# A fused decoder layer on eight cores: scale tables moved in the transfer order, identity products at waits in the loop's end

**Trace summary.** How to read it: one execution, slowest core, us unless ns; L and a number is a source line. 1 busy time by engine, 2 the same in 40 slices (tenths; PEclk the granted TensorE clock), 3 DMA queues, 4 the chain that set the end, 5 groups by cost and what they waited for, 6 DMA issues and landing times.

```text
span 391.8 us, 7915 instructions; the slowest of 8 cores (380.9 to 391.8 us)
## 1 busy us (share of the span) xinstructions
PE 344.9 (88%) x2729; PEld 238.8 (61%) x2729; DVE 262.4 (67%) x609; ACT 200.2 (51%) x441; POOL 132.9 (34%) x128
## 2 busy tenths in 40 slices
PE   8880499877988989999999999999996879999984
PEld 4780265776877966777877878777752214256321
DVE  2591229785968977879788788698786667543322
ACT  3840435486686694596785875966940000211010
POOL 0420121663534732835556457356310100000000
PEclk9997599896998998999999999999997555799998
DMA  7935696296774999997989968969348000000000
GB/s 220 326 135 111 158 297 173 87 243 216 235 228 112 242 297 278 269 327 202 315 274 281 293 227 292 288 221 302 111 171 314 0 0 1 2 0 2 0 2 13
DMA packets 28074, 71.17 MB, mean 182 GB/s; under 512 B 5013, under 2 KB 5343, under 8 KB 27391
## 3 DMA queue, kind: packets, MB, share of 16 engines
q1 hardware_dynamic: 28035, 70.67, 60.1%
HBM read 70.33 MB, written 0.33 MB: 180 GB/s over the span
## 4 chain that ended last, share of the span: by engine, by line
PE 59%; issue 11%; ACT 5%; DVE 4%; POOLq 0%; POOL 0%; ACTq 0%; DVEq 0%
PE bank L904 9%; PE bank L113 9%; PE bank L122 7%; PE bank L115 7%; PE bank L114 7%; PE bank L881 6%; PE bank L866 2%; PE bank L929 2%; PE bank L961 2%; PE bank L867 2%; PE bank L973 1%; PE bank L859 1%; ACT v L1076 1%; ACT L1093 1%; PE bank L1004 1%
## 5 line engine op out<-in xcount | busy, mean ns | idle before, releaser
L129 DVE SCALAR_TENSOR_TENSOR v<-bank,first,v 128x256 f32<-128x256 f32 x192 | 91.9, 479 | 33.2 <-ACT v L1076 31.4
L1419 POOL TENSOR_TENSOR w_lo<-raw_w,w_hi 128x512 fp32r<-128x512 f32 x61 | 79.7, 1306 | 100.4 <-ACT w_hi L1071 100.4
L113 PE MATMUL bank<-x_hi,w_hi 128*128 128x260 f32 x256 | 79.7, 311 | 3.1 <-ACT w_hi L386 1.7
L115 PE MATMUL bank<-x_hi,w_lo 128*128 128x260 f32 x256 | 73.3, 286 | 0.0
L114 PE MATMUL bank<-x_lo,w_hi 128*128 128x260 f32 x256 | 73.1, 286 | 0.0
L113 PEld LDWEIGHTS bank<-x_hi,w_hi 128*128 128x128 f32 x256 | 49.1, 192 | 24.2 <-issue 15.8
L1076 ACT ACTIVATE v<-bank,first 128x256 f32<-128x256 f32 x62 | 34.7, 560 | 47.4 <-PE bank L115 47.4
L114 PEld LDWEIGHTS bank<-x_lo,w_hi 128*128 128x128 f32 x256 | 49.1, 192 | 0.0
L115 PEld LDWEIGHTS bank<-x_hi,w_lo 128*128 128x128 f32 x256 | 49.1, 192 | 0.0
L1071 ACT ACTIVATE w_hi<-raw_w 128x512 fp32r<-128x512 f32 x61 | 37.7, 618 | 0.9 <-DMA raw_w<-in_w_main 0.6
L122 PE MATMUL bank<-raw_w,late 128*64 128x128 f32 x512 | 37.1, 291 | 1.1 <-PEq L183 1.1
(11 more groups left out here) (221 smaller groups left out, 634.9 us busy)
## 6 DMA issues: line engine op xcount, KB each, us to landing
raw_w<-in_w_main SPq DMA_DIRECT2D x64, 512.0 KB, 7.2
m_raw_o<-in_w_out SPq DMA_DIRECT2D x54, 256.0 KB, 6.4
raw_w<-in_w_pair SPq DMA_DIRECT2D x8, 512.0 KB, 7.2
csb<-cs_rows SPq DMA_DIRECT2D x16, 256.0 KB, 6.5
m_w_dn<-in_q_dn SPq DMA_DIRECT2D x10, 256.0 KB, 7.1
raw_w<-in_w_out SPq DMA_DIRECT2D x5, 512.0 KB, 7.3
q_gu<-in_q_gu SPq DMA_DIRECT2D x4, 344.0 KB, 11.7
p_wk<-in_wk_t SPq DMA_DIRECT2D x1, 1024.0 KB, 10.5
```

Of the source, the lines that this page charges most:

```text
L113: nc.tensor.matmul(out, w_hi, x_hi, start=first, stop=False)
L115: return nc.tensor.matmul(out, w_lo, x_hi, start=False, stop=last)
L129: return nc.vector.scalar_tensor_tensor(out=v[:, 0:n], in0=pre[:, PAD - lag:PAD - lag + n], scalar=conv_w[:, col, TAPS - 1 - lag:TAPS - la ...
L1419: nc.gpsimd.tensor_tensor(w_lo[:, n % HALVES, :], raw_w[:, slot(n), HID:], w_hi[:, n % HALVES, :].bitcast(F32), ALU.subtract).then_inc(S[" ...
```

**Timings so far.**

| | us |
|---|---|
| median of 3 runs (lowest, highest) | 392.81 (392.43, 393.43) |
| profiled execution, time | 393.59 |
| its span on the slowest core (5) | 391.8 |
| spans of all cores | 380.9 to 391.8 |
| TensorE busy over the span | 344.9 (88%) |
| VectorE busy over the span | 262.4 (67%) |
| the four scale and zero-point loads, issued one after the other | 3.54 to 7.17 |
| VectorE on the splitting and the zero points, busy | 2.5, between 24.56 and 30.57 |
| the two first decay loads (`csb`), issued at | 60.95 |
| their first use on VectorE | 79.16 |

**Task.**

```python
x = layernorm(x + mamba2(x))           # in_proj (512 -> 18560), conv of 4 taps, silu, chunked scan, gate, out_proj
x = layernorm(x + cross_attention(x, ctx))   # rmsnorm(features) @ Wk + bk, rmsnorm, softmax, @ features
# the feed-forward layer: W = sc[g_idx] * (wq - (zq[g_idx] + 1)), 4-bit wq and zq unpacked
w_gu = dequant(qweight_gu, qzeros_gu, scales_gu, g_idx_gu)      # 512 x 2752
w_d = dequant(qweight_down, qzeros_down, scales_down, g_idx_down)   # 1376 x 512
x = layernorm(x + (silu(x @ gate) * (x @ up)) @ w_d)
```

**Modification.** In the prologue the four loads of scales and zero points move from behind the `scan` load to behind weight pairs 2 to 5 and the store of `cs_rows`; the splitting on VectorE moves from steps 2 to 4 to steps 7 to 10; the stores of the tables move behind the fourth and fifth main tile, and their reloads behind the seventh. In the main loop, TensorE gets 50 products of the identity with 256 columns in bf16, into a bank that is free by then, at five places: 10 in step 67, 7 and 5 in step 69, 6 each in steps 73 and 74, and 16 in step 75.

```diff
@@ prologue, sync @@
             load(scan, "scan", "scan")
-            sp.wait_ge(S["tab"], 3)
-            sp.dma_start(sc[0:rows_gu, 0:cols_gu], dram["sc_gu"]).then_inc(ld["tab"], 16)
-            ...
             for g in range(2, W_RING):
                 load_pair(g)
...
             sp.dma_start(dram["cs_rows"], cs[:, COLS - OWN:]).then_inc(S["rows_out"], 16)
-            sp.wait_ge(S["tab"], 8)
-            sp.dma_start(flat("t_gu", TAB, cols_gu), ...)
-            sp.dma_start(flat("t_dn", TAB, cols_dn), ...)
-            sp.wait_ge(S["zs"], PACK + 1)
-            sp.dma_start(flat("z_gu", 1, cols_gu), ...)
-            sp.dma_start(flat("z_dn", 1, cols_dn), ...)
+            sp.wait_ge(S["tab"], 3)
+            sp.dma_start(sc[0:rows_gu, 0:cols_gu], dram["sc_gu"]).then_inc(ld["tab"], 16)
+            sp.dma_start(sc[:, cols_gu:], dram["sc_dn"]).then_inc(ld["tab"], 16)
+            sp.dma_start(qz[0:rows_gu, 0:cols_gu // PACK], dram["qz_gu"]).then_inc(ld["tab"], 16)
+            sp.dma_start(qz[:, cols_gu // PACK:], dram["qz_dn"]).then_inc(ld["tab"], 16)
             load_pair(6)
...
-            sp.wait_ge(S["t_out"], 16 * 4)
-            for to, name in ((K["tab_gu"], "t_gu"), ...):
-                sp.dma_start(to, dram[name]).then_inc(K["ld_tab"], 16)
             load_pair(7)
...
             load_main(3)
+            sp.wait_ge(S["tab"], 8)
+            (stores of t_gu and t_dn)
             load_main(4)
             sp.dma_start(K["fn_row"][:], ...)
+            sp.wait_ge(S["zs"], PACK + 1)
+            (stores of z_gu and z_dn)
             (csb loads 0 and 1, main tiles 5 and 6)
+            sp.wait_ge(S["t_out"], 16 * 4)
+            (the four reloads)
             sp.dma_start(K["wq"][:], dram["wq_t"]).then_inc(K["ld_late"], 16)
@@ prologue, vector @@
-                if p in (2, 3):
-                    split_scales(2 * p - 4)
-                    split_scales(2 * p - 3)
-                if p == 3:
+                if p in (KEY_LAG + 2, KEY_LAG + 3):
+                    split_scales(2 * (p - KEY_LAG - 2))
+                    split_scales(2 * (p - KEY_LAG - 2) + 1)
+                if p == KEY_LAG + 4:
+                    split_scales(4)
+                if p == KEY_LAG + 5:
                     zero_points()
-                if p == 4:
-                    split_scales(4)
@@ main, tensor @@
+            def keep_clock(count):
+                ident = K["ident"][:].bitcast(BF16)
+                for _ in range(count):
+                    nc.tensor.matmul(banks[3][:, 0:2 * P], ident[:, 0:P], ident[:, 0:2 * P], start=True, stop=True)
+
             for p in range(STEPS):
                 (project_x)
+                if p == TILES + 3:
+                    keep_clock(10)
                 (transpose_x)
+                if p == TILES + 5:
+                    keep_clock(7)
                 (scan)
+                if p == TILES + 5:
+                    keep_clock(5)
                 ...
                 if p in GU_STEPS:
                     expand_up(GU_STEPS.index(p))
+                if p in (TILES + 9, TILES + 10, TILES + 11):
+                    keep_clock(6 if p < TILES + 11 else 16)
```

More of the change, by code:

```diff
@@ L198, in _ @@
             load(scan, "scan", "scan")
-            sp.wait_ge(S["tab"], 3)
-            sp.dma_start(sc[0:rows_gu, 0:cols_gu], dram["sc_gu"]).then_inc(ld["tab"], 16)
-            sp.dma_start(sc[:, cols_gu:], dram["sc_dn"]).then_inc(ld["tab"], 16)
-            sp.dma_start(qz[0:rows_gu, 0:cols_gu // PACK], dram["qz_gu"]).then_inc(ld["tab"], 16)
-            sp.dma_start(qz[:, cols_gu // PACK:], dram["qz_dn"]).then_inc(ld["tab"], 16)
             for g in range(2, W_RING):
@@ L210, in _ @@
             sp.dma_start(dram["cs_rows"], cs[:, COLS - OWN:]).then_inc(S["rows_out"], 16)
-            flat = lambda name, a, c: dram[name].rearrange("(a g) n -> a (g n)", a=a).rearrange("a (p c) -> p a c", c=c)
-            sp.wait_ge(S["tab"], 8)
-            sp.dma_start(flat("t_gu", TAB, cols_gu), parts_sc[0:rows_gu, :, 0:cols_gu]).then_inc(S["t_out"], 16)
-            sp.dma_start(flat("t_dn", TAB, cols_dn), parts_sc[:, :, cols_gu:]).then_inc(S["t_out"], 16)
-            sp.wait_ge(S["zs"], PACK + 1)
-            sp.dma_start(flat("z_gu", 1, cols_gu), zero[0:rows_gu, 0:cols_gu].unsqueeze(1)).then_inc(S["t_out"], 16)
-            sp.dma_start(flat("z_dn", 1, cols_dn), zero[:, cols_gu:].unsqueeze(1)).then_inc(S["t_out"], 16)
+            sp.wait_ge(S["tab"], 3)
[3 more added lines that the diff above has]
+            sp.dma_start(qz[:, cols_gu // PACK:], dram["qz_dn"]).then_inc(ld["tab"], 16)
             load_pair(6)
@@ L226, in _ @@
             load(group_gu, "group_gu", "idx")
-            sp.wait_ge(S["t_out"], 16 * 4)
-            for to, name in ((K["tab_gu"], "t_gu"), (K["tab_dn"][:], "t_dn"), (K["zs_gu"][:], "z_gu"), (K["sz_dn"][:], "z_dn")):
-                sp.dma_start(to, dram[name]).then_inc(K["ld_tab"], 16)
             load_pair(7)
@@ L243, in _ @@
             load_main(3)
+            flat = lambda name, a, c: dram[name].rearrange("(a g) n -> a (g n)", a=a).rearrange("a (p c) -> p a c", c=c)
+            sp.wait_ge(S["tab"], 8)
+            sp.dma_start(flat("t_gu", TAB, cols_gu), parts_sc[0:rows_gu, :, 0:cols_gu]).then_inc(S["t_out"], 16)
+            sp.dma_start(flat("t_dn", TAB, cols_dn), parts_sc[:, :, cols_gu:]).then_inc(S["t_out"], 16)
             load_main(4)
             sp.dma_start(K["fn_row"][:], dram["fn_w"].partition_broadcast(P)).then_inc(K["ld_fn"], 16)
+            sp.wait_ge(S["zs"], PACK + 1)
+            sp.dma_start(flat("z_gu", 1, cols_gu), zero[0:rows_gu, 0:cols_gu].unsqueeze(1)).then_inc(S["t_out"], 16)
+            sp.dma_start(flat("z_dn", 1, cols_dn), zero[:, cols_gu:].unsqueeze(1)).then_inc(S["t_out"], 16)
             sp.wait_ge(S["rows_out"], 16)
@@ L255, in _ @@
                     .then_inc(K["ld_w"][(n + GROUPS) % W_RING], 16)
+            sp.wait_ge(S["t_out"], 16 * 4)
+            for to, name in ((K["tab_gu"], "t_gu"), (K["tab_dn"][:], "t_dn"), (K["zs_gu"][:], "z_gu"), (K["sz_dn"][:], "z_dn")):
+                sp.dma_start(to, dram[name]).then_inc(K["ld_tab"], 16)
             sp.dma_start(K["wq"][:], dram["wq_t"]).then_inc(K["ld_late"], 16)
```

**Predicted.** It took the early part as bound by DMA queue order and the loop's end as slowed by a half clock, with a weight-bound middle unchanged: 392.8 - 10.5 - 6 = about 376 us, between 368 and 386.

**Effect.** The edit saved 3.0% of the run time.

The changed kernel took 381.23 us (median of 4 runs, 379.98 to 381.61) beside 392.85 us of the kernel before: a ratio of 0.9698, 95% interval 0.9672 to 0.9723. Measured again on another chip, with the kernel before beside it, the ratio was 0.9760 (0.9704 to 0.9815). Ratios, and the medians of the experiments, leave out runs in which the cores of one die were disturbed, which left too few for a ratio of the products alone in their first measurement (two of four runs) and of the tables in step 5 (one of four; all four times are given, and rows from a core of the undisturbed die).

The account below looks back on a forecast made before the run.

Parts of the forecast that it names:

- 10.5 us from the prologue: Prologue: net early gain of about 10.5 us from the new transfer order, after a 3 us charge for late table work.
- 6 us from the loop's end: Loop's end: identity products hold the clock, 28 us stretch falls to 21 or 22; 6 us counted in all.
- The hole in the prologue closes: Prologue: pair 6 issued 10.5 us earlier, some 3 us of TensorE's 13.77 us hole remain, first key product saves 3.1 us.
- The counter-charge of 3 us for the tables: Prologue: 2.5 us of table work moves where VectorE is dense, decay and wq loads stand behind it; 3 us charged.
- in which I had said that nothing changes: Main loop, the weight-bound middle: no change in time claimed.
- The clock at the loop's end holds: Loop's end: products fill the waits through which the clock fell, TensorE's work falls to near 12 us; 6 us gained.
- a way to a slower time, 398 us: Clock falls despite fillers, 50 products delay real work 10 us, late loads eat most early gain; slower given 0.04.
- A microsecond or two behind the drain: Just behind the loop's end: the few microseconds at half clock add one or two, within the 6 us counted.

**Why the prediction was right in its time and wrong in its parts.**

I had forecast 376 us, between 368 and 386, and 381.23 us was measured. The main cause of the gain is the second part of the change: with the 50 identity products alone, in the old transfer order, the kernel took 382.42 us beside 391.36 us before, a ratio of 0.978 (0.973 to 0.983), and with both parts 381.30 us on the same chip. The changed transfer order alone took 392.43 us beside 393.71 us, a ratio of 0.9974 (0.9941 to 1.0007). So of the sum, 10.5 us from the prologue and 6 us from the loop's end, the larger term was wrong. That the time still lies in the range is in part luck: the loop's end gave more than I counted, and the range was wide enough for most of the larger term to be missing.

**The hole in the prologue closes: right.** The forecast was that weight pair 6 goes out near 22.5 us and some 3 us of the hole remain in which TensorE stands before the key products. It went out at 20.82 us, the hole went from 13.77 to 1.54 us, and the first key product from 6.74 to 3.70 us. TensorE was through with the prologue at 61.7 us and not 74.8 (medians of the cores).

**The counter-charge of 3 us for the tables: the step that failed.** Against the gain in the prologue I had charged 3 us, with no row behind the figure, for the late vector work on the tables, the late decay loads and the load of the query weights. They cost 9 to 12: of the 13.1 us by which TensorE ends the prologue earlier, 1.2 are left at the end of the main loop, and 4.1 of 13.3 where the old and the new order, both with the products, ran on one chip (medians of the cores). SyncE's list of transfers holds up everything behind a wait, and the wait for VectorE's splitting of the scales was not removed but moved: SyncE stood 11.7 us for it before and stands 16.6 us after, now with the last weight tiles, the decays, the stores and the reloads behind it. The prologue is a block that all engines leave together, so the end of SyncE's list is the earliest start of the loop: TensorE stood 7.4 us at this boundary (median of the cores) and not 1.1. The clock fell in that stop: on the slowest core it was 0.59 in the window from 60 to 72 us, with TensorE busy 2.83 of 12, and 0.72 over the first 10 us of the loop, where it had been 1.00. The first gate product of the loop took 1.98 us where it had taken 1.09. The loop, in which I had said that nothing changes, took 210.2 us and not 204.8; an estimate from the granted clock (one minus the clock, times the length, over the loop's first 200 us) puts 6.3 us of it down to the low clock, and 1.7 before.

That the late table work causes both losses is shown by the kernel in which only VectorE's table work was brought forward, into step 5 of the prologue, where VectorE stands idle: the wait was then met early, the boundary cost 1.1 or 1.2 us again, the loop took 205.8 us, and the times fell to 372.40 to 378.44 us. With the decay loads alone brought ahead of the wait the boundary still cost 7.4 us (median of the cores) and the time was 383.53 us; the decays were not it. That the longer loop comes from the low clock behind the stop is read from these rows; no run held the clock up across the stop.

That SyncE must wait for the stores at all has its reason in the data: the reload reads what the store wrote. The Trainium skill, DMA: Bandwidth & Descriptors, section "Two DMAs through the same engine are not ordered", asks for just this wait: "Make the issuing engine wait on the first DMA's semaphore before it issues the dependent DMA". No run here leaves it out. The trace shows what it costs when the store is late: 3.6 us before the reloads of the changed kernel. With the tables split early it does not appear among SyncE's waits.

**The clock at the loop's end holds: right, and worth more than I counted.** I counted 6 us for the drain, the stretch from the loop's last weight product to the first filler product behind the loop. It fell from 39.4 to 31.3 us (medians of the cores), 8.1 us, in every kernel that has the products, and stayed at 39.4 us with the changed transfer order alone, where the granted clock was 0.64 over it on the slowest core. With the products it was 1.00. TensorE's waits for VectorE that are left in the drain are at most 0.69 us each, where the longest was 2.1 us before, and VectorE, busy 24.3 of the 31.3 us, has a larger part in the chain at its end. I had named a way to a slower time, 398 us, in which the clock falls in spite of the products and the late loads eat most of the early gain; the second half came true and the first did not. The Trainium skill, TensorE: Matmul & The Clock Gate, section "What's actually happening", says that the throttled state is the default and that "activity releases the throttle"; the trace agrees in that the clock was 1.00 with the products in the waits and 0.51 over the drain's last 28 us without them.

**A microsecond or two behind the drain: missed.** The tail, from the first filler to the end, was 64.0 us before and 64.9 after; with the products in the old order it was 62.8. Over the 13 us that follow the drain the clock is 0.87 on the slowest core, where it was 0.63, and TensorE still stands 1.97 us there for the layer norm. The cores differ in the clock of the whole tail, after the change 0.94 on the core whose tail took 62.0 us and 0.88 on those with 66.2 and 66.3, and in the kernel before 0.94 at 62.0 and 0.83 at 67.7 and 67.8. What makes the clock of some cores fall more there was not found out.

Left open: the first measurement gave 0.970 for the whole change and the second 0.976, with intervals that overlap, and the products alone gave 5.6 us in a first measurement of two runs and 9.0 in the second. Whether the order adds a microsecond or nothing is within that.

**What to carry to other kernels.**

A wait in an in-order transfer list delays all that is listed behind it, so moving the transfers is half the work: the producer must be done before the list reaches the wait, or the hole moves along with it. Where a block ends with a joint exit of all engines, look at which engine's list ends last before and after a reordering; time saved on the busiest engine in front of it is lost otherwise. Where a profile shows TensorE at half clock in a stretch with short waits, fill the waits with products whose result nobody reads, and check that the stretch's other engine has room: here it took 8.1 us out of 39.4.

**What the runs showed of the hardware that was not expected.**

At full clock the identity products of 256 bf16 columns came 0.12 us apart: ten took 1.27 us and sixteen 1.92 us on the timeline, so all 50 cost some 6 us of TensorE's time inside a drain that became 8.1 us shorter. And in the drain of the kernel before, the clock stayed at half (0.51) for 28 us in which TensorE's records are busy for 22.48 us and no wait of it is longer than 2.1 us: a mostly busy TensorE in the profile did not mean a full clock there.
